# Four sets of shift matrices instead of two reused ones, in a four-block image kernel on one core

### What does this kernel compute?

```python
def _L2_conv_ref(x, w1, b1, a1, w2, b2, a2, wa, ba, aa):
    ...
    e1 = _conv1x1(x, w1, b1, a1).reshape(N, -1, HW)      # prelu(w x + b)
    e2 = _conv1x1(x, w2, b2, a2).reshape(N, -1, HW)
    asm = _conv1x1(x, wa, ba, aa).reshape(N, C, HW)
    score = softmax(einsum('nci,ncj->nij', e1, e2), axis=2)
    return einsum('nij,ncj->nci', score, asm).reshape(N, C, H, W)

def _L3_conv_ref(x, theta_s, w_dw, w_pw):
    ...   # z1..z4: the four neighbours of the shifted pixel, zero outside
    s = z1*(1-dy)*(1-dx) + z2*(1-dy)*dx + z3*dy*(1-dx) + z4*dy*dx
    s = s * w_dw[None, :, None, None]
    return einsum('bchw,oc->bohw', s, w_pw)

x = x + _L0_conv_ref(_gn(x), ...)
x = x + _L1_conv_ref(_gn(x), ...)
x = x + _L2_conv_ref(_gn(x), ...)
x = x + _L3_conv_ref(_gn(x), ...)
```

### Which lines change?

- Four sets of shift matrices, one for each group of 16 channels. Two lie in the stacks of attention operands, two in the second half of `RB`.
- Hats: DVE writes grid + theta, ACT takes the absolute value and forms max(0, 1 - it). For groups 0 and 1 this is done during the convolution, and 24 transfers of SP's queue place them; for groups 2 and 3 ACT and DVE place them between the shifts. DVE's have the opposite sign, which the copy after the shift in x takes back.
- The x matrices have the two halves of each row of pixels swapped between the images of a pair, and the last pointwise runs as four 64x64 matmuls for each pair, from the ninth back-transpose on between the transposes.
- No ninth pair; the attention's loops on PE, ACT and SP are written out.
- In the ramp the low parts of pair 0 are stacked by ACT's queue, statistics follow the maxima, and the squares of the means go through a matmul of their own.
- Normalizations 0 and 1 of the last block move from DVE to POOL.

```diff
+        ZEROED = (4, 8, 15, 16)
+        AM = [[v.rearrange("p (c m) -> p c m", c=CG) for v in vs]
+              for vs in ([R[:, k * L:(k + 2) * L].bitcast(F32) for k in (4, 6)],
+                         [R[:, k * L:(k + 2) * L].bitcast(F32) for k in (8, 10)],
+                         [RB[:, k * L:(k + 2) * L] for k in (8, 10)],
+                         [RB[:, k * L:(k + 2) * L] for k in (12, 14)])]
+        D1 = [WS[:, 0, i * HALF:(i + 1) * HALF].bitcast(F32) for i in range(2)]
...
 # SP
+            for g in range(2):
+                sp.wait_ge(s["am_zero"], ZEROED[g])
+                sp.wait_ge(s["hat_done"], 2 * g + 2)
+                for q in range(4):
+                    r = slice(32 * q, 32 * q + 32)
+                    sp.dma_start(AM[g][0][r, :, 32 * q:32 * q + 32], HAT[0][g][r]).then_inc(s["am_in"], 16)
+                    for x, to in ((0, q), (WW // 2, q ^ 1)):
+                        at = 32 * to + x
+                        sp.dma_start(AM[g][1][r, :, at:at + WW // 2], HAT[1][g][r, :, x:x + WW // 2])\
+                            .then_inc(s["am_in"], 16)
+                sp.wait_ge(s["am_in"], 16 * 12 * (g + 1))
...
 # DVE
             for p in (5, 6, 7):
                 for k in range(SLOTS1):
                     if k == 3:
-                        add1(p - 1, (p - 1) % 2)
+                        add_half(p - 1, 0)
+                        add_half(p - 1, 1)
...
+                    if k in (4, 5):
+                        v.wait_ge(s["x1_done"], 2 * p - 5 + k)
+                        stats(p - 1, k - 4)
...
             v.wait_ge(s["first_added"], 2 * PAIRS)
-            hat(0, 0)
+            v.wait_ge(s["sum_mm"], 2 * PAIRS - 4)
+            for g in (2, 3):
+                distance(g, 0)
+                distance(g, 1)
...
             add(3)
-            normed3(0)
             add(4)
-            normed3(1)
             for j in (5, 6, 7):
                 add(j)
-            hat(0, 1)
-            hat(1, 0)
-            hat(1, 1)
...
             for n in range(16):
                 v.wait_ge(s["s1_mm"], n + 1)
                 need(v, s["s2_mm"], n - 1)
                 v.tensor_copy(D1[n % 2], bank(n % 2)).then_inc(s["s1_copied"], 1)
-                if n in (0, 1):
-                    place(1, (2 * n, 2 * n + 1))
-                if n in (2, 7):
-                    hat(2 + n // 7, 1)
-                if n in (5, 6, 9, 10):
-                    at = 2 * (n % 4 - 1)
-                    place(1 + n // 4, (at, at + 1))
+                if n in (1, 2, 3, 4, 7, 8, 9, 10):
+                    place(2 + n // 7, n - 1 if n < 7 else n - 7)
...
 # ACT
             for n in list(range(8)) + list(range(8, 16, 2)):
-                if n == 8:
-                    a.wait_ge(s["am_zero"], 8)
-                    a.wait_ge(s["hat_done"], 3)
-                    for q in range(4):
-                        place(0, q)
...
-                if n < 11:
-                    place(1 + (n + 1) // 4, (n + 1) % 4)
+                if 2 <= n < 10:
+                    place(2 + (n - 2) // 4, (n - 2) % 4)
...
 # PE
+            def pointwise3(p):
+
+                need(t, s["res_done"], 2 * p - 2)
+                s3 = S3[:, p, :].rearrange("p (y x) -> p y x", x=WW)
+                for k in range(2):
+                    for image in range(2):
+                        src = image ^ k
+                        rows = slice(src * C, (src + 1) * C)
+                        i = mm(PS[image * C:(image + 1) * C, 4 + 2 * (p % 2) + k, :]
+                               .rearrange("p (y x) -> p y x", y=HH), mat("wpw")[rows, src * C:(src + 1) * C],
+                               s3[rows, :, k * WW // 2:(k + 1) * WW // 2])
+                    i.then_inc(s["pw_mm"], 1)
...
                 i.then_inc(s["bk_mm"], 1)
+                if n == 9:
+                    t.wait_ge(s["bk_act"], 4)
+                    t.wait_ge(s["bk_dve"], 4)
+                if n >= 9 and n % 2:
+                    pointwise3((n - 9) // 2)
...
-            for j in range(4):
-                mm(bank(4 + j), mat("wpw"), half(S3, j // 2, j % 2)).then_inc(s["pw_mm"], 1)
-            with t.Fori(1, PAIRS // 2) as k:
-                for j in range(4):
-                    t.wait_ge(s["res_done"], 4 * k + j - 3)
-                    mm(bank(4 + j), mat("wpw"), half(S3, 2 * k + j // 2, j % 2)).then_inc(s["pw_mm"], 1)
+            for p in range(4, PAIRS):
+                pointwise3(p)
```

More of the change, by code:

```diff
@@ L266, in build, with stacks_in @@
         LAST = [2, 3] + list(range(5, 2 * CHUNKS, 2))
-        NMOVES = 12
+        NMOVES, NLOW = 12, 4
+        def stacks_in(n):
+            return 16 * NMOVES * n - 16 * NLOW
         CG = 16
+        ZEROED = (4, 8, 15, 16)
         D = RB[:, 0:PAIRS * L].rearrange("p (c g) -> p c g", c=C)
[L272 to L277, removed]
+        AM = [[v.rearrange("p (c m) -> p c m", c=CG) for v in vs]
[4 more added lines that the diff above has]
+        D1 = [WS[:, 0, i * HALF:(i + 1) * HALF].bitcast(F32) for i in range(2)]
+        HAT = [[t.rearrange("p (c y) -> p c y", c=CG)
+                for t in (W[:, OFF[w]:OFF[w] + HALF], RB[:, (30 + a) * HALF:(31 + a) * HALF],
+                          EX[:, a * HALF:(a + 1) * HALF], EX[:, (2 + a) * HALF:(3 + a) * HALF])]
+               for a, w in enumerate(("e12", "bc0"))]
         E = RA.rearrange("p b n -> p (b n)").rearrange("p (x g c) -> p x g c", g=4, c=C)
@@ L353, in stacked @@
                 for src, places in ((zh, ((0, 32), (0, 64))), (zl, ((64,), (32,)))):
+                    if src is zl and isinstance(q, int) and q == 0:
+                        continue
                     if src is zl:
@@ L380, in _ @@
             stacked(2, 2)
[L381 to L384, removed]
+            for q in range(3, PAIRS):
+                stacked(q, q % 3)
+            sp.wait_ge(s["stack_in"], stacks_in(PAIRS))
+            for g in range(2):
[9 more added lines that the diff above has]
+                sp.wait_ge(s["am_in"], 16 * 12 * (g + 1))
             for p in range(PAIRS - 1):
@@ L699, in add_first, with attend @@
                 v.tensor_tensor(SA[b][par], PT[0][par], PT[1][par], ALU.add).then_inc(s["first_added"], 1)
-            def attend(p, b, lead=True, lag=True, v0=9, extra={}):
+            def attend(p, b, lead=True, lag=True, v0=9, extra={}, last={}):
                 for n in range(2 * CHUNKS):
@@ L708, in attend @@
                             maximum(p + 1, n, h)
-                        if n in (3, 5):
+                        if n in (3, 5) and p + 2 < PAIRS:
                             operands(p + 2, n // 5)
@@ L723, in attend @@
                         add_first(p, b, n - 4)
+                    if n in last:
+                        last[n]()
                     if lag:
@@ L731, in attend, with distance @@
                     both_parts(p + 1, 1)
+            grid = mat("grid", WW).unsqueeze(1).to_broadcast([P, CG, WW])
+            def distance(g, a):
+                tv = mat(("thy", "thx")[a], C)[:, g * CG:(g + 1) * CG].unsqueeze(2).to_broadcast([P, CG, WW])
+                v.tensor_tensor(HAT[a][g], grid, tv, ALU.add).then_inc(s["hat_d"], 1)
             v.wait_ge(s["edges_done"], 3)
@@ L736, in _ @@
             for p in range(4):
+                if p in (1, 2):
+                    distance(p - 1, 0)
+                    distance(p - 1, 1)
                 if p:
@@ L778, in end7, with gather @@
                 return stats(7, h)
[L780 to L783, removed]
+            def gather():
+                for p in range(3, PAIRS):
+                    i = v.bn_aggr(MV[:, p, :], BST[:, p, :, :].rearrange("p h k -> p (h k)"))
+                i.then_inc(s["stat_ready"], 1)
+            attend(0, 0, lag=False, v0=7, last={1: lambda: add_half(7, 0, 0), 2: lambda: add_half(7, 1, 0),
+                                                6: lambda: end7(0), 7: lambda: link(end7(1)), 10: gather,
+                                                12: lambda: coefs_var(GN2B, 3, PAIRS)})
             coefs_shift(GN2B, 3, PAIRS)
@@ L786, in _, with place @@
                 attend(p, p % 3)
[L789 to L810, removed]
+            def place(g, q):
+                v.wait_ge(s["am_zero"], ZEROED[g])
+                v.wait_ge(s["hat_abs"], 2 * g + 2)
+                r = slice(32 * q, 32 * q + 32)
+                for x, to in ((0, q), (WW // 2, q ^ 1)):
+                    at = 32 * to + x
+                    i = v.tensor_scalar(AM[g][1][r, :, at:at + WW // 2], HAT[1][g][r, :, x:x + WW // 2], -1.0, 0.0,
+                                        ALU.add, ALU.min)
+                i.then_inc(s["am_dve"], 1)
             def normed3(p):
@@ L867, in _, with add3 @@
                 v.tensor_copy(D1[n % 2], bank(n % 2)).then_inc(s["s1_copied"], 1)
-                if n in (0, 1):
-                    place(1, (2 * n, 2 * n + 1))
-                if n in (2, 7):
-                    hat(2 + n // 7, 1)
-                if n in (5, 6, 9, 10):
```

(110 more changed lines are left out.)

53 lines of the change are left out of this document (23 added, 30 removed).

### Where does the old version spend its time?

How to read it: one execution, slowest core, us unless ns; L and a number is a source line. 1 busy time by engine, 2 the same in 40 slices (tenths; PEclk the granted TensorE clock), 3 DMA queues, 4 the chain that set the end, 5 groups by cost and what they waited for, 6 DMA issues and landing times.

```text
span 725.2 us, 9273 instructions
## 1 busy us (share of the span) xinstructions
PE 636.6 (88%) x2786; PEld 284.3 (39%) x2786; DVE 549.1 (76%) x873; ACT 429.8 (59%) x738; POOL 389.2 (54%) x244
## 2 busy tenths in 40 slices
PE   3795888887889979999899999999999999857697
PEld 1332323332543322234344344444444443247683
DVE  6896899999724567689488886978787876967356
ACT  2477789998632403063575847475766757674660
POOL 2444788788220411029769595969788693103300
PEclk9897999999999989999999999999999999979799
DMA  9000000000044552303030211203030300000005
GB/s 317 5 0 0 1 0 0 0 0 0 2 104 119 130 130 68 82 4 84 0 88 1 62 26 30 60 1 87 0 87 0 87 0 1 0 2 0 1 1 231
DMA packets 16822, 32.85 MB, mean 45 GB/s; under 512 B 4496, under 2 KB 4624, under 8 KB 16656
## 3 DMA queue, kind: packets, MB, share of 16 engines
q1 hardware_dynamic: 15664, 28.38, 14.8%
q10 hardware_dynamic: 1120, 4.02, 2.2%
HBM read 5.83 MB, written 4.19 MB: 14 GB/s over the span
## 4 chain that ended last, share of the span: by engine, by line
PE 58%; DVE 19%; issue 8%; ACT 6%; POOL 5%; SPq 1%; DMA 1%; POOLq 0%; DVEq 0%; ACTq 0%
PE PS L1651 15%; PE PS L1638 10%; PE PS L1616 9%; PE PS L1529 5%; DVE RB L454 3%; PE PS L1538 2%; PE PS L1607 2%; DVE RB L820 2%; DVE SM L434 2%; PE PS L1669 2%; DVE RB L530 2%; PE PS L1811 1%; DVE RB L537 1%; DVE PS L522 1%; PE PS L1456 1%
## 5 line engine op out<-in xcount | busy, mean ns | idle before, releaser
L670 DVE TENSOR_REDUCE SM<-PS 128x1 f32<-128x512 f32 x256 | 165.2, 684 | 61.9 <-PE PS L1616 61.5
L1090 ACT ACTIVATE RB<-PS 128x512 f32<-128x512 f32 x256 | 138.9, 594 | 85.7 <-PE PS L1638 85.0
L1329 POOL TENSOR_TENSOR RB<-RB 128x1024 f32<-128x1024 f32 x60 | 141.1, 2373 | 2.0
L1616 PE MATMUL PS<-R 96*128 96x512 f32 x256 | 88.2, 416 | 10.5 <-DMA R<-R 4.4
L1638 PE MATMUL PS<-R 98*128 98x512 f32 x256 | 95.0, 450 | 1.3 <-ACT RB L1090 1.3
L1651 PE MATMUL PS<-RB 128*64 128x512 f32 x320 | 85.4, 616 | 0.0
L1638 PEld LDWEIGHTS PS<-R 98*128 98x128 f32 x256 | 38.6, 188 | 82.5 <-ACT RB L1090 56.2
L1456 PE MATMUL PS<-RA,W 128*128 (+1 forms) x128 | 63.0, 636 | 8.8 <-DVE RB L530 5.4
L1616 PEld LDWEIGHTS PS<-R 96*128 96x128 f32 x256 | 48.4, 192 | 45.2 <-DVE SM L670 21.3
L1329 POOL TENSOR_TENSOR EX<-EX,RB 128x1024 f32<-128x1024 f32 x24 | 56.5, 2373 | 0.8
L1319 POOL TENSOR_TENSOR WS<-RA,WS 128x512 fp32r<-128x512 f32 x14 | 21.8, 1559 | 57.8 <-ACT WS L1074 39.5
(11 more groups left out here) (176 smaller groups left out, 1148.5 us busy)
## 6 DMA issues: line engine op xcount, KB each, us to landing
R<-WS SPq DMA_DIRECT2D x84, 128.0 KB, 2.4
X<-x SPq DMA_DIRECT2D x8, 512.0 KB, 8.2
RB<-RB SPq DMA_DIRECT2D x32, 128.0 KB, 3.4
RB<-RB ACTq DMA_DIRECT2D x14, 280.5 KB, 3.4
out<-X SPq DMA_DIRECT2D x7, 512.0 KB, 2.6
R<-R SPq DMA_DIRECT2D x24, 128.0 KB, 2.4
W<-pack SPq DMA_DIRECT2D x1, 1072.0 KB, 12.9
out<-X SPq DMA_DIRECT2D x2, 256.0 KB, 2.4
```

The source lines that it names most:

```text
L670: v.tensor_reduce(MX[:, par, tile, h:h + 1], bank(2 + h), AX.X, ALU.max)\
L1090: act(slot[:, h * HALF:(h + 1) * HALF], bank(4 + h), ACT.Exp).then_inc(s["p_ready"], 1)
L1329: i = g.tensor_tensor(out, out, PT[j % SLOTS][par], ALU.add)
L1616: mm(bank(2 + h), stack(b, par, 0)[0:96, tile * P:(tile + 1) * P], stack(b, par, 1)[0:96, h * HALF:(h + 1) * HALF]).then_inc(s["s_mm"], 1)
```

### How long did it take before?

| | |
|---|---|
| time, median of 3 runs | 728.28 us (725.48 to 729.7) |
| profiled execution: its own time | 727.03 us |
| its span in the profile | 725.2 us |
| mean granted PE clock | 0.962 |
| PE busy | 636.6 us (88%) |
| DVE busy | 549.1 us (76%) |
| ACT busy | 429.8 us (59%) |
| POOL busy | 389.2 us (54%) |

### Did it help?

Faster: a run takes 3.9% less time than it did.

| | before | after |
|---|---|---|
| time, median of 3 runs | 728.28 us | 699.69 us (696.0 to 701.01) |
| ratio of the times | | 0.9605, 95% interval 0.9577 to 0.9634 |
| profiled execution: time / span | 727.03 / 725.2 us | 699.69 / 697.9 us |
| mean granted PE clock | 0.962 | 0.972 |
| PE busy | 636.6 us (88%) | 625.1 us (90%) |

A forecast was written before the change was run, and what follows sets the result against it. The end was taken as bound in turn by VectorE closing attention, placement into two reused sets, and copies plus additions after the shifts; minus 12, 6, 2.5, 3 and 1, about 24.5 off 728.3, gave 704 us, range 696 to 715.

The forecast's parts named there:

- The stage of the per-channel shifts: Shift stage, 44.9 us: four sets of matrices, half placed ahead by DMA, end the waiting for rebuilt sets; minus 12 us.
- The attribution: Shift stage: beyond about 33 us, the time is waiting for one of two reused sets to be rebuilt.
- Before the shifts: End of attention: removing three VectorE hats (6.5 us), moving two normalizations and four fewer ScalarE placements start shifts about 6 us earlier.
- The two normalizations given to GpSimd: Ahead of the shifts: moving them off VectorE helps start the shifts earlier, counted within the same about 6 us.
- After the shifts: VectorE's 8 copies and 16 additions (19.5 us) become the only limit, about 21 us instead of 23.5; minus 2.5 us.
- The ramp: Start of the ramp: four stack transfers on another queue and statistics behind the maxima cut PE's wait; about minus 3 us.
- The ninth pair: Stage without idle PE: dropping the ninth pair's operands saves about a microsecond of PE; minus 1 us.
- The case for slower: Placing DMAs in small pieces: at twice 0.11 us per packet, shifts start some 40 us late, kernel near 742 us; slower 0.04.

### Why was the prediction right, and where it was not?

The prediction was 704 us, in a range of 696 to 715; 699.69 were measured. It forecast 24.5 us less; the medians differ by 28.6 and the profiles' spans by 27.3, of which 1.5 were there ahead of everything that the change touches.

**The main cause: shifts that waited for ScalarE to finish placing matrices.** The stage of the per-channel shifts has 32 groups of four matmuls, 0.89 us each when nothing holds them, and took 44.9 us before and 31.2 after. The prediction said 12 us less; it was 13.7. The cause was shown on the old kernel, with two sets of matrices and no placement by DMA. When only GpSimd's two late hats (6.4 us each, started only after the buffer before had been placed from) were computed ahead in buffers of their own, the stage took 38.5 us and the kernel 721.4 instead of 728.1. When ScalarE's placements were also moved one copy earlier, and one group of them ahead of the shifts, the stage took 31.8 us and the kernel 715.6 instead of 727.6. With all hats and placements of the second half of the channels left out it took 32.4 us, the kernel 716.0. Part of what the waits cost, 5 us, came as slower matmuls: the granted clock was 0.89 over the old stage and 1.00 over the new one.

**The attribution failed in one point.** The prediction put the waiting down to a set that has to be rebuilt, and its end to four sets, half of them placed by DMA. The reuse of two sets held next to nothing: with both timing faults mended, two sets came within 0.6 us of four. The size came out near 12 all the same, because the change takes away the late hats and the late placements together with the reuse. What counted was when a hat starts and behind which of ScalarE's copies the last placement of a group stands.

**Before the shifts, about 6 us were forecast and 5.6 came, but not by the path named.** The step said that three hats hold VectorE for 6.5 us ahead of the last scaling. With those hats alone moved into earlier waits of VectorE the kernel gained nothing (ratio 0.9998): the sums of the last pair came later, 1.5 us of it behind the moved hats, and from these sums to the first shift only 1.1 us was gained. The root of the last normalization then waited for ScalarE's seven transpose copies, and four placements of 2.6 us stood ahead of ScalarE's last normalization. The change takes those placements away too, and that stretch fell from 24.4 to 19.4 us. So that the sum came near the forecast is in part luck. How the 5.0 us divide was read from the traces, not tried apart. From ScalarE's first transpose copy to the root it took 8.0 us before and 6.0 after; these 2.0 us the moved hats alone brought too. From the root to the start of ScalarE's last normalization it took 3.8 and 1.2, the placements' 2.6 us. From the sums to the first copy it took 4.7 and 3.3: TensorE had idled 2.6 us ahead of them before and 1.9 after, and its granted clock over them was 0.64 and 1.00. From that normalization on to the first shift 1.0 us was lost (7.9 and 8.8), where the transposes ran at 0.79 before and 0.66 after.

**The two normalizations given to GpSimd** stood in the same 6 us, without a price of their own. They free VectorE for twice 0.81 us, but between the sums of the last two pairs only 0.6 us came. The first on GpSimd took 1.20 us, as the same form does in the kernel before, while VectorE took statistics. The second, beside VectorE's additions, took 3.28 us (612.24 to 615.52), and one of the additions 2.02 instead of 1.22. The Trainium skill says in "SBUF — State Buffer", section "Who interferes with whom", that a VectorE instruction with two SBUF inputs contends with a GpSimd instruction that reads SBUF. The trace agrees: here both slowed down, and with the hats moved into earlier waits an addition of 0.69 us took 2.87 beside GpSimd's.

**After the shifts** VectorE's 8 copies and 16 additions were said to be the only limit, 21 us instead of 23.5. The mechanism is right and the size was off: to the last addition it took 19.0 us. VectorE was busy 17.2 us, and it hardly waited. The 19.5 us of the prediction were counts times mean durations; neighbouring operations overlap, and the busy times of the same two groups were 11.1 and 7.4 us, 18.5 together, already before. Afterwards an addition and its neighbour took 1.27 us together, where before they took 1.53. The last stores took 0.6 us more than before, so 3.9 us came in all. With the old pointwise put back alone, the stretch to the end took 26.1 us instead of 22.3. The four 64x64 matmuls of a pair take 1.02 us together (from their start to the start of what follows them), a pair's two 128x128 ones before took 1.75 (14.0 us for eight pairs). The smaller pieces and their place between the transposes were not tried apart. The Trainium skill, "TensorEngine Tiling (Array Packing)", section "The Solution", has the array split into four independent 64x64 tiles. The trace agrees with tiles that work at once: four in turn, at the 0.87 us of one old matmul of as many columns, would take 3.5 us.

**The ramp**: about 3 us were forecast, 2.5 came, and 2.4 went again when the stack transfers and the statistics were put back (702.05 us, with an interval that overlaps the changed kernel's). By the traces 1.3 us are the second queue (16.5 us from the additions to the first score rows before, 15.3 after) and 1.3 the statistics behind the maxima (3.4 and 2.1 us from the next additions to TensorE's rows).

**The ninth pair** was priced at a microsecond of TensorE, and the pair's period in which it was made did fall from 40.14 to 39.15 us (between the same matmuls of two neighbouring pairs). But over the whole steady stage only 0.1 us was gained. At its start, behind a wait of TensorE, the granted clock was 0.50 in both executions (the lower of TensorE's two levels, 1.2 GHz), and it came back later in the changed one: over the first 7 us it was 0.76 before and 0.56 after, and the first period took 1.1 us longer. One execution of each doesn't say whether that belongs to the change.

**The case for slower** was priced ten times too high. It took 0.11 us of one DMA engine for a packet from the queue table's mean, though those packets are 1.8 KB on average, and got 42 us for a set. In the changed kernel the pieces of 64 and 128 bytes took 0.011 us (3168 packets, 20.4% of 16 engines in 10.5 us), and a set of twelve transfers 10 to 11 us from the first issue to the last landing, of which issuing them took 8 to 9:

```profile
560.94 0.58 SPq L401 DMA_DIRECT2D R<-W  x1
561.57 1.30 SPq L404 DMA_DIRECT2D R<-W  x2
...
598.37 0.58 SPq L401 DMA_DIRECT2D R<-RB  x1
...
605.04 1.30 SPq L404 DMA_DIRECT2D R<-RB  x2
```

(Timeline of SP's queue: the first set is issued from 560.94, the second from 598.37 to 606.3; the first shift is at 644.36.) They landed 2.0 to 2.2 us after issue.

### What carries over to other kernels?

Where two engines alternate over a few buffers, look first at when the producer may start and behind which instruction of its own queue the last piece stands; here that was worth 13 us of the stage, and more buffers 0.6 us at most. Removing work from an engine that the chain of waits names moves the end only as far as the next queue's order allows: read what the next engine in the chain has in its queue, and what a third engine does beside the place to which the work goes. Price a DMA of small pieces from pieces of that size.

### What did the runs show of the hardware?

- GpSimd needed 1.93 us for min or max followed by a multiplication on 128x512 fp32 elements, and 1.20 us for multiply-add on 128x1024: three times as much for each element. These four operations were 7.7 of the 12.34 us that GpSimd was busy in the old stage. Groups of instructions of the kernel before, in the shift stage:

```profile
L1387 POOL TENSOR_SCALAR EX<-W 128x512 f32<-128x512 f32 x2 | 3.9, 1932 | 0.2
L1388 POOL TENSOR_SCALAR W<-W 128x512 f32<-128x512 f32 x2 | 3.8, 1924 | 0.2
```

and a group of multiply-adds over the whole kernel before:

```profile
L1308 POOL TENSOR_SCALAR RA<-X,SM 128x1024 f32<-128x1024 f32 x6 | 7.2, 1196 | 0.3
```

- A wait of TensorE cost more than itself: with only GpSimd's hats computed ahead, TensorE idled 2.0 us in the shift stage, and the next groups of four matmuls took 1.78, 1.71 and 1.08 us instead of 0.89, another 1.9 us. The granted clock over them was 0.63, where before the wait it was 1.00.
- Small operations of VectorE were held for the whole of a GpSimd addition that ran beside them: one that takes 0.69 us took 2.87 (from 596.67, beside an addition from 596.61 to 598.99), the next, of 0.43 us, took 2.48.
